# Attention layers: queries and output projection as fp32 products, normalised rows made by ScalarE, output bias added by GpSimd

**Profiler page.** The page is one execution under the profiler, slowest core; times in us unless marked ns, Lnnn a source line. Parts: engine busy times, 40 slices in busy tenths (PEclk is TensorE's granted clock), DMA queues, the critical chain, the costliest instruction groups (busy, mean ns, idle before and its releaser), DMA issues. The chain is left out here.

```text
span 2350.9 us, 45451 instructions
## 1 busy us (share of the span) xinstructions
PE 1924.0 (82%) x13714; PEld 1634.0 (70%) x13714; DVE 1716.2 (73%) x3976; ACT 1128.9 (48%) x2974; POOL 989.1 (42%) x1141
## 2 busy tenths in 40 slices
PE   3998557657888699999988999458889688888997
PEld 2776456645666499999975666358888466658996
DVE  1555899977999755556548888567777599977775
ACT  2332466654666533333325666333333366655554
POOL 0000122223666434444435565367776366642221
PEclk8999698887999899999999999769999899998998
DMA  5000000002000000000010000000000100000002
GB/s 170 1 0 18 1 1 0 0 1 68 1 0 0 18 1 1 0 0 0 0 38 1 0 0 0 19 1 0 0 0 1 36 1 0 0 1 1 0 0 72
DMA packets 27291, 26.60 MB, mean 11 GB/s; under 512 B 2545, under 2 KB 26437, under 8 KB 27205
## 3 DMA queue, kind: packets, MB, share of 16 engines
q1 hardware_dynamic: 27205, 25.54, 3.5%
HBM read 21.34 MB, written 4.19 MB: 11 GB/s over the span
## 5 line engine op out<-in xcount | busy, mean ns | idle before, releaser
L1346 POOL TENSOR_TENSOR L_prob<-L_raw,L_inv 128x512 f32<-128x512 f32 x192 | 204.4, 1064 | 292.2 <-DVE L_inv L1162 292.2
L1735 POOL TENSOR_TENSOR L1f_hid_lo<-L1f_hid,L1f_hid_hi 128x256 fp32r<-128x256 f32 x160 | 117.8, 741 | 221.3 <-ACT L1f_hid_hi L1696 221.3
L84 PE MATMUL ps<-L1f_xt_hi,L1f_w_hi 128*128 128x256 f32 x640 | 185.1, 289 | 0.3 <-DVE L1f_w_lo L1381 0.3
L1260 ACT ACTIVATE L_pt<-ps 128x512 f32<-128x512 f32 x192 | 114.7, 597 | 143.2 <-PE ps L999 139.1
L1690 ACT ACTIVATE L1f_gate<-ps 128x256 f32<-128x256 f32 x160 | 61.5, 384 | 250.8 <-PE ps L84 250.8
L84 PE MATMUL ps<-L1f_xt_hi,L1f_w_lo 128*128 128x256 f32 x640 | 180.9, 283 | 0.0
L84 PE MATMUL ps<-L1f_xt_lo,L1f_w_hi 128*128 128x256 f32 x640 | 180.9, 283 | 0.0
L1145 DVE TENSOR_REDUCE L_neg_max<-ps 128x8 f32<-128x616 f32 x192 | 152.5, 794 | 34.9 <-PE ps L983 33.8
L1614 DVE TENSOR_TENSOR L1f_hid<-L1f_gate,ps 128x256 f32<-128x256 f32 x160 | 67.2, 420 | 140.6 <-ACT L1f_gate L1690 140.6
L84 PE MATMUL ps<-L3f_xt_hi,L3f_w_hi 128*128 128x256 f32 x512 | 149.6, 292 | 5.5 <-DVE L3f_w_lo L1381 5.5
L1967 ACT ACTIVATE L3f_act<-ps,expert_b 128x256 f32<-128x256 f32 x256 | 107.3, 470 | 91.7 <-PE ps L84 90.7
(11 more groups left out here) (344 smaller groups left out, 6784.3 us busy)
## 6 DMA issues: line engine op xcount, KB each, us to landing
x_resid<-in_x SPq DMA_DIRECT2D x1, 4096.0 KB, 17.2
out_x<-x_resid SPq DMA_DIRECT2D x1, 4096.0 KB, 13.5
w_ffn<-in_w_t SPq DMA_DIRECT2D x2, 1024.0 KB, 8.9
w_ffn<-in_expert_w SPq DMA_DIRECT2D x2, 1024.0 KB, 6.5
ctx_t<-in_ctx_t SPq DMA_DIRECT2D x1, 1232.0 KB, 5.7
L0x_hq_tok<-in_ctx SPq DMA_DIRECT2D x1, 1232.0 KB
w_att<-in_W_qv SPq DMA_DIRECT2D x1, 1024.0 KB, 5.6
w_ffn<-in_experts_gate SPq DMA_DIRECT2D x2, 512.0 KB, 4.5
```

Source lines behind the costliest of these rows:

```text
L84: last = pe.matmul(out, lhs[a], rhs[b], start=start and i == 0, stop=stop and i == 2)
L1260: a.activation(pt[:, m, :, t * P:(t + 1) * P], c.ps[:, PT_BANK + n % 2, :].rearrange("p (i s) -> p i s", i=NP), ACT.Copy).then_inc(pt_done, 1)
L1346: g_.tensor_tensor(prob[:, n, 0:HC * C64].rearrange("p (h s) -> p h s", s=C64), src[:, :, 0:C64], by.broadcast_to([P, HC, C64]), ALU.mult)
L1735: g.tensor_tensor(hid_s[1][:, r, :], hid[:, r, :], hid_s[0][:, r, :].bitcast(F32), ALU.subtract).then_inc(hid_lo_done, 1)
```

**Timings so far.**

- time, median of 3: 2353.97 us (2353.08 to 2355.91)
- profiled execution: 2352.73 us, span 2350.9 us
- eight batches of L1, 620 to 740 us: busy PE, DVE, ACT, POOL: 106.44, 111.84, 80.69, 73.85 us
- granted clock in that stretch: 1.00
- there, one VectorE xn, low part of x, low part of O: 799, 640, 479 ns
- there, POOL's idle time before its scaling, waiting for DVE's inverse: 47.7 us

**Task.**

```python
x = x + _L1_xattn_ref(_layernorm(x, axis=-1), ctx_1024, ctx_1024, ...)   # also L2 (with a mask) and L3
...
def _L1_xattn_ref(x_q, x_k, x_v, W_Q, b_Q, W_K, b_K, W_V, b_V, W_O, b_O):
    Q = (x_q @ W_Q + b_Q).reshape(B, L, H, dk).transpose(0, 2, 1, 3)
    K = (x_k @ W_K + b_K).reshape(B, S, H, dk).transpose(0, 2, 1, 3)
    V = (x_v @ W_V + b_V).reshape(B, S, H, dk).transpose(0, 2, 1, 3)
    scores = jnp.einsum('bhld,bhsd->bhls', Q, K) / jnp.sqrt(jnp.float32(dk))
    attn = jax.nn.softmax(scores, axis=-1)
    ctx = jnp.einsum('bhls,bhsd->bhld', attn, V)
    return ctx.transpose(0, 2, 1, 3).reshape(B, L, H * dk) @ W_O + b_O
```

**Modification.** In the three attention layers, queries and projection are single fp32 products of the raw weights, so the splits of the weights, of x and of O fall away. ScalarE makes the normalised rows xn (two calls a batch, behind the value copies) where VectorE did, and GpSimd makes the scale and shift for them. The output bias is loaded to all partitions and added to x by GpSimd, once xn has been made from x, and TensorE's bias product goes. The order of everything else stays.

```diff
             return core.sem(f"{name}_{n}", ctx)
 
         wq, wk, wv, wo = (core.w_att[:, i * KC * D:(i + 1) * KC * D].rearrange("p (k n) -> p k n", k=KC) for i in range(4))
-        bias_col, bo_row = c.att_bias_col[name], sb("bo_row", [1, D])
-        norm = Norm(core, name, ctx)
-        wq_s = [sb("wq_hi", [P, KC, D], F32R), sb("wq_lo", [P, KC, D], F32R)]
-        wo_s = [sb("wo_hi", [P, KC, D], F32R), sb("wo_lo", [P, KC, D], F32R)]
-        bo_rows = sb("bo_rows", [P, D], F32R)
+        bias_col, bo_wide = c.att_bias_col[name], sb("bo_wide", [P, D])
+        norm = Norm(core, name, ctx, on_act=True)
...
-        xt = [sb("xt_hi", [P, KC, S], F32R), sb("xt_lo", [P, KC, S], F32R)]
+        xt = sb("xt", [P, KC, S])
...
-        ot = [sb("ot_hi", [P, KC, S], F32R), sb("ot_lo", [P, KC, S], F32R)]
+        ot = sb("ot", [P, KC, S])
...
-            sp.dma_start(bo_row[:, :], c.io[f"{name}_bias_row"]).then_inc(row_loaded, 16)
+            sp.dma_start(bo_wide[:, :], c.io[f"{name}_bias_row"].broadcast_to([P, D])).then_inc(row_loaded, 16)
...
 
             def queries(b):
                 pe.wait_ge(xt_done, upto(b, 1))
-                if isinstance(b, int) and b == 0:
-                    pe.wait_ge(w_split, 2)
                 for m in range(KC):
                     for k in range(KC):
-                        last = split3(pe, c.ps[:, F_BANK, m * S:(m + 1) * S], [w[:, k, m * P:(m + 1) * P] for w in wq_s],
-                                      [x[:, k, :] for x in xt], k == 0, k == KC - 1)
+                        last = pe.matmul(c.ps[:, F_BANK, m * S:(m + 1) * S], wq[:, k, m * P:(m + 1) * P], xt[:, k, :],
+                                         start=k == 0, stop=k == KC - 1)
                 last.then_inc(q_banked, 1)
 
             def scores(b, p, n):
                 m, t = n // TB, n % TB
+                if masked and n == 0 and isinstance(b, int) and b == 0:
+                    pe.wait_ge(mask_ready, 1)
...
             def project(b):
 
                 pe.wait_ge(ot_done, upto(b, KC))
-                if isinstance(b, int) and b == 0:
-                    pe.wait_ge(bias_ready, 4 if masked else 3)
                 for t in range(TB):
                     to = c.ps[:, O_BANK, t * D:(t + 1) * D]
                     for m in range(KC):
-                        split3(pe, to, [x[:, m, t * P:(t + 1) * P] for x in ot], [w[:, m, :] for w in wo_s], m == 0, False)
-                    last = pe.matmul(to, c.ones_sq_r[:, :], bo_rows[:, :], start=False, stop=True)
+                        last = pe.matmul(to, ot[:, m, t * P:(t + 1) * P], wo[:, m, :], start=m == 0, stop=m == KC - 1)
                 last.then_inc(y_banked, 1)
 
...
-                v.tensor_scalar(mask_add[:, :, :], mask_i[:, :, :], 1.0, -1e30, ALU.is_equal, ALU.mult).then_inc(bias_ready, 1)
-            v.wait_ge(row_loaded, 16)
-            v.tensor_copy(bo_rows[:, :], c.zero_rows[:, :]).then_inc(bias_ready, 1)
-            v.wait_ge(bias_ready, 2 if masked else 1)
-            v.tensor_copy(bo_rows[0:1, :], bo_row[:, :]).then_inc(bias_ready, 1)
-            v.wait_ge(bias_ready, 3 if masked else 2)
-            v.tensor_tensor(bo_rows[LO_ROW:LO_ROW + 1, :], bo_row[:, :], bo_rows[0:1, :].bitcast(F32), ALU.subtract).then_inc(bias_ready, 1)
-            for i, (raw_w, (hi, lo)) in enumerate(((wq, wq_s), (wo, wo_s))):
-                v.wait_ge(w_hi_done, i + 1)
-                v.tensor_tensor(lo[:, :, :], raw_w, hi[:, :, :].bitcast(F32), ALU.subtract).then_inc(w_split, 1)
+                v.tensor_scalar(mask_add[:, :, :], mask_i[:, :, :], 1.0, -1e30, ALU.is_equal, ALU.mult).then_inc(mask_ready, 1)
 
...
-            def x_low(b):
-                v.wait_ge(xt_hi_done, upto(b, 1))
-                if second(b, 1):
-                    v.wait_ge(q_banked, upto(b - 1, 1))
-                v.tensor_tensor(xt[1][:, :, :], c.ps[:, F_BANK, :].rearrange("p (k s) -> p k s", k=KC),
-                                xt[0][:, :, :].bitcast(F32), ALU.subtract).then_inc(xt_done, 1)
-
...
-            def o_low(b, m):
-                v.wait_ge(ot_hi_done, upto(b, KC, m + 1))
-                if second(b, 1):
-                    v.wait_ge(y_banked, upto(b - 1, 1))
-                biased_low(ot[1][:, m, :], O_BANK, m, bias_col[:, 2, m:m + 1], ot[0][:, m, :], ot_done)
...
                 e, f, q, g = b - 1, b + 1, 1 - p, b + 2
-                if exists(e):
-                    o_low(e, 1)
                 if exists(f):
                     max_shift(f, q, 0)
                 if exists(b):
                     max_shift(f, q, 1)
                 if exists(e):
                     v.wait_ge(y_banked, upto(e, 1))
+                    v.wait_ge(x_biased, upto(e, 1))
                     rows = c.x[:, bass.ds(e * TB, TB), :]
                     v.tensor_tensor(rows, rows, c.ps[:, O_BANK, :].rearrange("p (t d) -> p t d", t=TB), ALU.add).then_inc(x_done, 1)
                 if exists(f):
                     sums(f, q, 0)
-                if exists(g):
-                    norm.dve_xn(v, g, p, lambda v: v.wait_ge(norm.turned, upto(b, 1)))
                 if exists(f):
                     max_shift(f, q, 2)
                     keep_tail(f, q)
                     sums(f, q, 1)
-                if exists(g):
-                    x_low(g)
                 if exists(f):
                     max_shift(f, q, 3)
-                if exists(b):
-                    o_low(b, 0)
-                if exists(f):
                     sums(f, q, 2)
                 if exists(g):
                     q_low(g, p)
...
             a.wait_ge(*c.loaded[name])
-            for raw_w, (hi, _) in ((wq, wq_s), (wo, wo_s)):
-                a.activation(hi[:, :, :], raw_w, ACT.Copy).then_inc(w_hi_done, 1)
...
-                a.activation(ot[0][:, m, :], c.ps[:, O_BANK, m * S:(m + 1) * S], ACT.Identity,
-                             bias=bias_col[:, 2, m:m + 1]).then_inc(ot_hi_done, 1)
+                a.activation(ot[:, m, :], c.ps[:, O_BANK, m * S:(m + 1) * S], ACT.Identity,
+                             bias=bias_col[:, 2, m:m + 1]).then_inc(ot_done, 1)
...
                     exps(f, q, 1)
                     place_values(f, q)
+                if exists(g):
+                    norm.act_xn(a, g, p, lambda a: a.wait_ge(norm.turned, upto(b, 1)))
                 if exists(b):
                     keep(b, "unit2")
                 if exists(g):
                     a.wait_ge(norm.turned, upto(g, 1))
                     if second(g, 1):
                         a.wait_ge(q_banked, upto(f, 1))
-                    a.activation(xt[0][:, :, :], c.ps[:, F_BANK, :].rearrange("p (k s) -> p k s", k=KC), ACT.Copy).then_inc(xt_hi_done, 1)
+                    a.activation(xt[:, :, :], c.ps[:, F_BANK, :].rearrange("p (k s) -> p k s", k=KC), ACT.Copy).then_inc(xt_done, 1)
                 if exists(b):
                     keep_o(b, 0)
                 if exists(f):
...
+            def add_bias(b):
+
+                if isinstance(b, int) and b == 0:
+                    g_.wait_ge(row_loaded, 16)
+                g_.wait_ge(norm.xn_done, upto(b, TB))
+                rows = c.x[:, bass.ds(b * TB, TB), :]
+                g_.tensor_tensor(rows, rows, bo_wide[:, :].unsqueeze(1).broadcast_to([P, TB, D]), ALU.add).then_inc(x_biased, 1)
 
...
                 if exists(g):
                     repeat(g, p)
+                if exists(g):
+                    add_bias(g)
                 if exists(f):
                     scale(f, q, 2)
```

More of the change, by code:

```diff
@@ L898, in attention @@
         pt13 = sb("pt13", [HC * R13, 2, S])
-        ot = [sb("ot_hi", [P, KC, S], F32R), sb("ot_lo", [P, KC, S], F32R)]
+        ot = sb("ot", [P, KC, S])
         if masked:
             mask_i, mask_add = c.mask_i, sb("mask_add", [P, TB, S2], BF16)
-        bias_ready, row_loaded = sem("bias_ready"), sem("row_loaded")
+        mask_ready, row_loaded, x_biased = sem("mask_ready"), sem("row_loaded"), sem("x_biased")
         kt_banked, kt_hi_done, kt_done = sem("kt_banked"), sem("kt_hi_done"), sem("kt_done")
-        w_hi_done, w_split = sem("w_hi_done"), sem("w_split")
         v64_zero, rep_done, v_banked = sem("v64_zero"), sem("rep_done"), sem("v_banked")
         v64_done, v13_done = sem("v64_done"), sem("v13_done")
-        xt_hi_done, xt_done, q_banked = sem("xt_hi_done"), sem("xt_done"), sem("q_banked")
-        qt_hi_done, qt_done, ot_hi_done = sem("qt_hi_done"), sem("qt_done"), sem("ot_hi_done")
+        xt_done, q_banked = sem("xt_done"), sem("q_banked")
+        qt_hi_done, qt_done = sem("qt_hi_done"), sem("qt_done")
         k_diag_done = sem("k_diag_done")
```

**Outcome.** The edit cost 3.1% of the run time.

The change made the kernel slower: 2427.01 us (2425.71 to 2428.75) against 2353.52 us, ratio 1.0313, 95% interval 1.0295 to 1.0330. The profiled execution took 2425.71 us with a span of 2424.0 us, 73.1 more than before.

What follows compares the result with a forecast made beforehand. A loop crossing engines, not VectorE's load, was taken to pace each batch. Net +0.6 us a batch over about 42 batches made +25 us, less 18 at the layer ends, about +7: 2361 us, range 2342 to 2381.

Steps and rivals of the forecast that it cites:

- The loop and the price of xn: Cross-engine loop of each attention batch: 3.2 us off VectorE almost all outside it; xn on ScalarE turns x 1.15 us later.
- The price of the fp32 queries: Queries in each batch's loop: four fp32 products take about 1.1 us against 1.66 for twelve fp32r, a gain of 0.57.
- The clock: TensorE, less busy, may be granted the lower clock for longer, which would add time; no size given.
- The ends of the layers: Exposed work at layer ends: no weight splits, no low part of x and O, shorter projection; 6 us a layer saved.
- The rival: xn only 0.4 us a call, ends give 8 us a layer, loop grows 0.25 us a batch: about 2341 us; faster 0.22.

**Why the prediction was wrong.**

The forecast was 2361 us, with a range of 2342 to 2381, and the kernel took 2427. Slower was the likelier outcome in the forecast (0.56), and slower came; the size was wrong: of the 73 us it saw 7.

**Main cause.** The time of a batch is set by one loop through the engines, not by the sum of work on any of them. In this loop TensorE turns x, the normalised rows xn, for the batch after next, and it can do so only when xn is made. Before, VectorE made xn, and it was ready just where ScalarE ended its head-by-head exponentials and value copies: in one batch of L1 TensorE had waited 0.71 us for it and turned x 0.04 us after these copies. The change put the two calls that make xn, 1.09 us, behind these copies on ScalarE, so x is turned 1.15 us later in each batch (4.16 us after the exponentials begin instead of 3.01), and from there TensorE goes on to the queries without another wait, in mid L1 of both kernels. Over 45 batches this is 52 us, and about 15 more come with the clock, below. With xn alone moved in the kernel before, the time was 2419.1 us, 63 above it; with xn alone moved back in the kernel after, it was 2354.5, ratio to before 0.9993 (0.9983 to 1.0003). So the move of xn is the whole of the net loss.

**The loop and the price of xn: right in what they forecast.** The prediction said that VectorE's relief of 3.2 us a batch lies almost wholly off the loop, and that two calls of 0.59 us, read from another layer, would turn x about 1.15 us later. The trace shows 592 ns for one call in these layers too, and 1.15 us. It also shows where the relief went: VectorE's idle time ahead of its maxima rose from 34.9 to 203.7 us. One thing is loose in it. VectorE's xn was what TensorE waited for in the kernel before, so this part of the relief did lie on the loop, side by side with ScalarE's copies that ended at the same time. It gained nothing because ScalarE's xn took its place and ended later; what VectorE without xn is worth when no other engine is slowed by it, no run shows.

**The price of the fp32 queries: wrong by 0.79 us a batch, 36 us in all.** This is the step that failed most. The prediction had four fp32 products at 1.1 us in place of twelve fp32r ones at 1.66, a gain of 0.57 us; they cost 0.22 instead. A group of fp32 products in the trace before had a count of 8 and 1.99 us, and it was read as eight products, hence 1.1 us for four. But the code issues four products there a batch: an fp32 product leaves two records. The four products of the queries take 1.89 us, and they follow each other 0.43 us apart, against 0.12 for fp32r products, so the twelve fp32r products (1.66 us) were a little faster than the four fp32 ones. The step from the first query product to the high part of the queries grew from 1.79 to 2.01 us at the full clock, where 1.2 was forecast. The count could have been held against the code: two parts times two halves of the contraction are four. The Trainium skill ("FP8 and Floating Point Precision", section "TensorE Precision Notes") says that a true FP32 product takes four passes through the array; the trace agrees, 0.43 against 0.12 us.

**The clock: named, but not priced.** The prediction added only that a less busy TensorE may be granted the lower clock for longer. The wait for xn, 1.90 us in one batch of L1, made TensorE idle in front of x, and in nine batches of L1 and L3 the granted clock then fell to its lower level (1.2 GHz instead of 2.4) for some microseconds: in that batch the queries began 4.42 us after x was turned instead of 2.92. Summed over the nine, these steps are 14.5 us longer. From the third batch of each layer on, all nine came behind waits of 1.78 us or more and none behind those of 1.37 us or less; three of the longer waits had no drop behind them, and why is open. With transposes that nobody reads put into that wait, the clock of mid L1 stayed at 1.00 and the time fell from 2427.0 to 2408.8 us. So this is worth about 15 to 18 us, and it comes with the move of xn. The Trainium skill ("TensorE: Matmul & The Clock Gate", section "A second HAM failure mode: psum-queue depth-cycling") tells of a kernel that cycles through PSUM banks, in which frequent short idle times between groups of matmuls let the clock swing between its levels. The trace agrees as to the swings, with a mean of 0.96 in mid L1 where it was 1.00; the idle times here are waits for ScalarE.

**The ends of the layers: too high.** The estimate was 6 us a layer, 18 in all. What lies outside the 15 batches of each layer gained 8.5 us. Part of it had been counted on a shorter projection, which at twice the fp32 product's assumed price is not shorter: at the full clock its four products take 1.89 us, the fourteen before took 1.90. What of the 8.5 us comes from which part of the change was not measured.

**The sum.** The time from the first to the last value copy, the three layers together, grew from 686.8 to 768.4 us, by 81.6. Of this, 52 us are the place of xn, 13 the rest of the change (699.6 us with xn alone back on VectorE), and the 17 that are left fit the clock. Less 8.5 at the ends this makes 73. The prediction had, over 42 batches, 48 for xn, a gain of 24 for the queries, nothing for the clock and a gain of 18 at the ends. The split between clock and rest is worked out, not timed apart, within a few microseconds.

**The rival.** The way to a faster kernel that the prediction held strongest had xn at 0.4 us a call and 8 us gained at each layer's ends. Neither came: 0.59 us and 2.8.

**What to carry to other kernels.**

Ask of moved work not which engine is full, but behind which instruction of the new engine it lands, and whether the loop that paces a batch runs through that place: with xn's two calls put ahead of the value copies instead of behind them, x was turned 0.6 us earlier in each batch and the kernel took 2383.5 us instead of 2427.0, while 3.2 us a batch of freed VectorE paid for none of the loss. Hold the count of a group in the profile against the loops of the code before a price is read from it, since a product can leave more than one record. When a change makes TensorE wait in every batch, price the clock as well; a run with useless products in the wait tells what it costs.

**What the runs showed of the hardware.**

- Four fp32 products of 128x128 with 256 columns took 1.89 us at the full clock, 0.43 us from one to the next, and each left two records; one of the three fp32r products that stand for it took 0.12 us, so three took 0.35.
- TensorE's granted clock fell to half within mid L1 after an idle time of 1.90 us, and the drops came back in later batches, nine in L1 and L3, all behind idle times of 1.78 to 2.13 us; ten useless transposes in the wait left 0.8 us of it at most in mid L1, kept the clock there at 1.00 and made the whole kernel 18 us faster.
- GpSimd's addition of a broadcast row, 128x512 fp32, took 1.27 us; ScalarE's scale and shift of 128x256 fp32 with both taken from a tile took 0.59 us, while VectorE's form of it had means of 0.79 and 0.89 in these layers of the kernel before.
